# Sliding-window attention: the copy that widens the inverse softmax sums moves from VectorE to GpSimd

### Which function is being tuned?

```python
Q = (x @ Wq).reshape(B, T, KV_GROUPS, QG, D)      # T 1024, 4 groups of 4 heads, D 16
K = (x @ Wk).reshape(B, T, KV_GROUPS, D)
V = (x @ Wv).reshape(B, T, KV_GROUPS, D)
scores = jnp.einsum('btgqd,bsgd->bgqts', Q, K) / jnp.sqrt(jnp.float32(D))
allowed = (j <= i) & (i - j < SWA_SIZE)           # SWA_SIZE 128
scores = jnp.where(allowed[None, None, None], scores, NEG_INF)
p = jax.nn.softmax(scores, axis=-1)
att = jnp.einsum('bgqts,bsgd->btgqd', p, V).reshape(B, T, M)
return att @ Wo + bo
```

### What does the change do?

The copy rexp<-rsums leaves VectorE's instruction stream and becomes an instruction of GpSimd. There it stands between the select of the high part and that of the low part of a tile's fourth unit. The wait for the transposes of the tile before goes with it, and VectorE's reciprocal now waits until the copy of the tile before has read rsums.

```diff
+            def widen_sums(i):
+
+                if i:
+                    pool.wait_ge(s_rt, i)
+                pool.wait_ge(s_rd, i + 1)
+                pool.tensor_copy(rexp[:], rsums[:].rearrange("p g h -> p h g").unsqueeze(3).to_broadcast([P, QG, KV, GR]))\
+                    .then_inc(s_rexp, 1)
+
             def own_tile(j, k, first=False):
 
                 u, s = 8 * j + k, k % 2
                 if not (first and k < 2):
                     pool.wait_ge(s_av, u - 1)
                 for w, there in ((0, s_pah), (1, s_pal)):
+                    if w and u % 4 == 3:
+                        widen_sums(u // 4)
                     pool.wait_ge(there, u + 1)
                     pool.affine_select(out=pcur[:, s, w, :].rearrange("p (h q) -> p h q", h=QG),
                                        in_=pall[:, s, w, :].rearrange("p (h q) -> p h q", h=QG),
                                        compare_op=ALU.is_ge, fill=0.0, base=0,
                                        pattern=[[0, QG], [1, P]], channel_multiplier=-1).then_inc(s_pm, 1)
@@
             def invert_sums(i, k):
                 dve.wait_ge(s_exp[1], 4 * i + 4)
+                if not (isinstance(i, int) and i == 0):
+                    dve.wait_ge(s_rexp, i)
                 dve.reciprocal(rsums[:], psums[:, k, :, :]).then_inc(s_rd, 1)
-                if not (isinstance(i, int) and i == 0):
-                    dve.wait_ge(s_rt, i)
-                dve.wait_ge(s_rd, i + 1)
-                dve.tensor_copy(rexp[:], rsums[:].rearrange("p g h -> p h g").unsqueeze(3).to_broadcast([P, QG, KV, GR]))\
-                   .then_inc(s_rexp, 1)
```

### Where does the old version spend its time?

The page is one execution under the profiler, slowest core; times in us unless marked ns, Lnnn a source line. Parts: engine busy times, 40 slices in busy tenths (PEclk is TensorE's granted clock), DMA queues, the critical chain, the costliest instruction groups (busy, mean ns, idle before and its releaser), DMA issues.

```text
span 395.1 us, 6858 instructions
## 1 busy us (share of the span) xinstructions
PE 313.5 (79%) x1766; PEld 260.9 (66%) x1768; DVE 283.3 (72%) x733; ACT 195.2 (49%) x604; POOL 164.2 (42%) x212
## 2 busy tenths in 40 slices
PE   6798585788899948979999998579699079999920
PEld 2686455667799427857787886468578078999810
DVE  4877464697877188568999999795764827877726
ACT  2254135454556202668989887662542324555510
POOL 8237700066644204256665665460257000444430
PEclk9669868998999985998999999999769669999975
DMA  7879324022322240344454432910023240342237
GB/s 235 218 178 288 118 95 109 15 59 80 104 61 83 86 164 15 78 97 91 109 120 104 96 91 52 243 48 0 18 92 121 97 108 14 96 120 72 84 98 258
DMA packets 59877, 41.63 MB, mean 105 GB/s; under 512 B 28731, under 2 KB 54719, under 8 KB 59712
## 3 DMA queue, kind: packets, MB, share of 16 engines
q1 hardware_dynamic: 56096, 32.73, 31.2%
q0 software_dynamic: 3744, 8.47, 5.8%
HBM read 21.14 MB, written 13.60 MB: 88 GB/s over the span
## 4 chain that ended last, share of the span: by engine, by line
PE 41%; DVE 37%; ACT 7%; issue 6%; DMA 4%; another core or an unknown queue 4%; POOL 1%; DVEq 0%; POOLq 0%; ACTq 0%; SPq 0%
PE psum L912 21%; PE psum L1014 4%; ACT prob L824 4%; DVE x L1437 3%; DVE psum L1515 3%; DVE nmax L1518 3%; PE psum L953 2%; PE psum L1015 2%; PE psum L1002 2%; PE psum L980 2%; DMA yab<-y_dram 2%; DVE xa L1245 2%; DVE act_h L1375 2%; DVE bst L1226 2%
## 5 line engine op out<-in xcount | busy, mean ns | idle before, releaser
L551 POOL DMA_INDIRECT y_dram<-y,yi x46 | 46.9, 1019 | 104.5 <-DVE y L1431 100.4
L608 POOL TENSOR_SCALAR_AFFINE_SELECT pcur<-pall 128x512 fp32r<-128x512 f32 x64 | 42.0, 658 | 36.2 <-ACT pall L841 23.5
L824 ACT ACTIVATE prob<-psum,nmax 128x128 f32<-128x128 f32 x128 | 45.3, 367 | 12.3 <-DVE nmax L1518 12.0
L540 POOL DMA_INDIRECT xg_dram<-xa,idx x32 | 32.7, 1022 | 31.0 <-DVE idx L1344 22.1
L912 PE MATMUL psum<-guh,th 128*128 x92 | 34.1, 370 | 9.1 <-DVE tl L1410 8.6
L1014 PE MATMUL psum<-dnw,uh 128*128 x92 | 38.7, 442 | 0.4 <-DVE ul L1421 0.4
L700 ACT ACTIVATE sg<-psum 128x176 f32<-128x176 f32 x46 | 14.6, 318 | 36.2 <-PE psum L912 33.9
L912 PE MATMUL psum<-guh,tl 128*128 x92 | 30.1, 327 | 0.0
L912 PE MATMUL psum<-gul,th 128*128 x92 | 29.9, 325 | 0.0
L912 PE MATMUL psum<-shh,hh 128*128 128x256 f32 x48 | 15.9, 331 | 17.3 <-DVE hl L1379 16.5
L1141 PE MATMUL psum<-pall,vprev 128*128 128x512 f32 x64 | 23.7, 452 | 3.3 <-DVE pall L1560 1.6
(11 more groups left out here) (247 smaller groups left out, 970.9 us busy)
## 6 DMA issues: line engine op xcount, KB each, us to landing
xg<-xg_dram SPq DMA_DIRECT2D x46, 130.0 KB
yab<-y_dram SPq DMA_DIRECT2D x8, 512.0 KB, 5.0
qring<-qs SPq DMA_DIRECT2D x64, 64.0 KB, 2.0
xg_dram<-padrow SPq DMA_DIRECT2D x17, 130.0 KB
graw<-w_blocks SPq DMA_DIRECT2D x8, 256.0 KB, 3.5
kring<-keys SPq DMA_DIRECT2D x14, 128.0 KB, 2.4
wsm<-w_small SPq DMA_DIRECT2D x1, 1216.0 KB
sraw<-w_blocks SPq DMA_DIRECT2D x3, 384.0 KB, 6.9
```

The costliest lines, as they stand in the source:

```text
L540: pool.indirect_dma_start(xg_dram, bass.IndirectOffsetOnAxis(ap=idx[:, a, t:t + 1].bitcast(U32), axis=0), xa[:, t, :], None, bounds_check= ...
L551: pool.indirect_dma_start(y_dram, bass.IndirectOffsetOnAxis(ap=yi[:, s % YR:s % YR + 1].bitcast(U32), axis=0), y[:, s % YR, :], None, boun ...
L608: pool.affine_select(out=pcur[:, s, w, :].rearrange("p (h q) -> p h q", h=QG), in_=pall[:, s, w, :].rearrange("p (h q) -> p h q", h=QG), c ...
L824: i = act.activation(prob[:, s, h * P:(h + 1) * P], bank[2 * s + h // 2][:, lo:lo + P], ACT.Exp, bias=nmax[:, s, h:h + 1], accum_out=psums ...
```

### How fast was the old version?

| what | value |
|---|---|
| time, median of 3 runs | 397.19 us (397.15 to 401.28) |
| profiled execution: its own time, span | 397.16 us, 395.1 us |
| busy over the span: TensorE, VectorE, ScalarE, GpSimd | 79%, 72%, 49%, 42% |
| attention units in the trace | about 178 to 273 us |
| busy from 210 to 221 us: TensorE, VectorE, ScalarE, GpSimd | 10.84, 10.34, 9.49, 6.83 us |
| chain that ended last, whole span: TensorE, VectorE | 41%, 37% |

### Faster or slower?

Run time went up by 1.4%.

The changed kernel takes 404.36 us (median of 10 runs, 403.42 to 410.37), the kernel before 399.45 us beside it (median of 10). The ratio is 1.0136, 95% interval 1.0091 to 1.0182: slower by 5.4 us, between 3.6 and 7.3. The profiled execution took 404.67 us itself, with a span of 402.9 us. A few executions of any of these kernels are disturbed and longer; the ratios leave them out, the medians don't.

The account below looks back on a forecast made before the run. A cross-engine chain through VectorE's widening copy and TensorE was taken to end each attention tile. 5 + 0.9 (first tile) + 0.4 - 0.3 + 0.5 = +6.5 us on 397.2 gave 403.7 us, range 399.5 to 408.5.

Parts of the forecast that it names:

- the main term: Attention, tiles 1 to 4 and the last: rexp ready later on GpSimd, each losing 1.0 us, about 5 us.
- strongest rival: Attention: VectorE's work is the true limit, its gain soaks up rexp's delay; 391.5 us; faster by over 1%: 0.13.
- a tile's loss: Tiles 1 to 4 and the last: 0.3 us for the select's end plus 0.7 for the copy, 1.0 us each.
- The select's end 0.3 us behind the old date: GpSimd's first select of the last unit, shrunk to 0.64 us, ends at 218.96, after rexp's old 218.66.
- The copy was put at 0.7 us: The widening copy on GpSimd: estimated from its 0.66 us select of the same columns; 1.3 us at worst.
- a gain of 0.3 us in the sixth: Sixth tile: VectorE's own work with the last part's layernorm is the chain, so about 0.3 us is gained.
- a loss of 0.4 us in the seventh: Seventh tile: GpSimd's select was done early, so only about 0.4 us is lost.
- The 0.5 us for waits on one more engine: Added to the whole sum: waits on one more engine cost about 0.5 us.

Follow-up runs that it names:

- the repeat: The changed kernel, unaltered, run once more on the chip of the next run, with its own trace: 403.75 us, ratio 1.0121 to the kernel before.

### Why was the prediction right, and which terms were mis-sized?

The prediction was 403.7 us, slower by over 1%, and the change measured 404.36 us, 1.36% slower (interval 0.91% to 1.82%). The two times are nearer than the forecast deserves: 403.7 was the 397.2 us of three runs of the kernel before plus 6.5 us, and ten runs put that kernel at 399.45 us and the change at 5.4 us. The direction and the mechanism of the main term were right; the sizes came out by terms that made up for each other, as the next paragraphs say.

**The main cause** is the date at which TensorE gets the widened sums. In the kernel before, VectorE's copy is done right behind the reciprocal, and TensorE then runs transposes, values, projection and the next scores without a gap, for which VectorE waits. On GpSimd the copy waits for the end of the product's low part and for one select, and becomes ready later; the period of the third, fourth and fifth tiles grows from 10.3 or 10.5 to 11.0 us. Three measurements show it. With the changed kernel's copy put one select earlier on GpSimd, and nothing else changed, the time was 0.04% over before (-0.37% to 0.44%), the period 10.40 us. In a kernel in which VectorE kept its copy, and TensorE only had to wait for the end of a second copy on GpSimd, the time was 1.48% over before (interval 0.67% to 2.28%, four runs) and the period 11.26 us. Without that wait, the same second copy cost 0.14% (-0.38% to 0.66%; by the medians 2.6 us), with a period of 10.60 us.

**What VectorE gains is worth next to nothing here.** The prediction's strongest rival was that VectorE, 94% busy in that stretch, was the true limit, and that its 5.7 us of copies would come back as 391.5 us. The kernel that gave TensorE the same late date and left VectorE all its copies was no slower than the change within the intervals (1.48% against 1.36%). The trace after shows why: VectorE does its product and select earlier, then stands idle for up to 1.62 us in a tile, since ScalarE's next result is itself behind the late transposes. A nearly full engine was a link of the chain, and the chain found another link.

**The size of a tile's loss was taken too high, 1.0 us; it is 0.50 to 0.83 us, mostly about 0.7.** The step had three terms. The select's end 0.3 us behind the old date was right, with the select back at 0.64 us once no copy of VectorE ran beside it. The copy was put at 0.7 us; it is 0.61 us, and adds 0.57 us to the chain. Not in the sum at all was what comes back later. TensorE's values (0.69 us in the chain before, 0.47 us after) no longer wait for VectorE's low part, and GpSimd's first select of the next tile's last unit starts 9.75 us instead of 9.89 us behind the tile's transposes. That is 0.14 us: 0.3 + 0.57 - 0.14 = 0.73. In one tile of the kernel before the copy had taken 0.88 us instead of 0.66, and there the loss is only 0.50 us.

On the copy's own time, the Trainium skill, GPSIMD Engine Reference, section 3.1, says that bodies of at most two operations per element are bound by the read and write ports at 1.03 cycles per element, and gives about 2.6 for two inputs; at the page's 1.2 GHz that is an estimate of 440 ns for 512 elements, without the start of the instruction. The trace's 609 ns lies 170 ns above it, and what these are no run shows; it agrees with the page in that it is near the select's 635 ns, and far from the 1281 ns of GpSimd's two-input work of the same width.

**The sixth and seventh tile were taken the wrong way round.** Forecast were a gain of 0.3 us in the sixth, where VectorE's layernorm work was taken to be the chain, and a loss of 0.4 us in the seventh. Measured are +0.73 and -0.47 us: in the sixth, GpSimd's copy is again behind the product's low part, and TensorE waits 0.83 us for it; in the seventh VectorE's layernorm work is in the way, and its reciprocal starts 14.13 us behind the sixth tile's transposes instead of 15.06 us. That its relief from the copies is the reason is likely, but wasn't tested. In the first trace of the change the clock also stood at half for a part of this tile (0.50 from 254 to 257 us, 1.00 before the change); where it didn't, with the matmuls of zeros described below, the step was 15.18 instead of 15.41 us. Together the two tiles make +0.26 us, where +0.1 was forecast, so by luck the sum hardly suffered.

**The 0.5 us for waits on one more engine** isn't seen: in seven of the eight tiles the copy follows the select without a gap, and in the seventh it waits 0.28 us for the reciprocal. The term had no source, and no run shows it. The wait added to the reciprocal cost nothing that the trace shows.

**A term was missing: TensorE's clock.** The trace of the change shows TensorE waiting 3.66 us for the last tile's sums (2.79 us before), and then at half clock: work that took 4.55 us took 6.99 us, and 6.93 us in a second trace of the same kernel. Fourteen matmuls of zeros in that wait kept the clock at 1.00, the work took 4.53 us, and the kernel 0.24% more than before (-0.29% to 0.76%) instead of 1.21% (0.63% to 1.79%); these intervals overlap. That the change's longer wait is what lowers the clock isn't shown. In both traces of the changed kernel it fell 2.1 or 2.2 us into the wait, when TensorE had stood for less time than the 2.79 us of the kernel before. With the last tile's copy back on VectorE a trace shows half clock after 2.78 us of waiting (in the longest of that kernel's ten runs), with the extra copy on GpSimd the clock fell about half a microsecond behind a wait of 2.78 us, and with the copy one select earlier it stayed full after 3.05 us. So the kernel before may lose its clock at this place too, in executions of which there is no trace. The Trainium skill, TensorE: Matmul & The Clock Gate, section "What's actually happening", says that the gate opens and closes by how busy the array has been recently. By that rule, idle time before the last transposes risks half speed behind them, and the two traces of the changed kernel agree, with 2.4 us, as does the one with the matmuls of zeros, at full speed.

**The sum.** The traces give 4.4 us for the later dates and 2.4 us for the clock, 6.9 us together; measured are 5.4 us (3.6 to 7.3) and, in the repeat, 4.8 us (2.5 to 7.2). The forecast of 6.5 us was near the traces' sum by luck: tiles counted too high (about 1.6 us, and 0.5 us for waits) stood in for the clock's 2.4 us. What stays open: with the clock held up, the kernel should still be 4.4 us over before by the dates of its tiles, while its ratio allows at most 3.0 us. How often the kernel before loses its clock at that place wasn't measured. That the later layers give some of the delay back isn't seen: from the layernorm's transposes to the end the traces of the two kernels and of the six experiments take 123.6 to 127.1 us, 124.3 us in the kernel before and 127.1 and 124.9 us in the two of the changed kernel.

### What carries over to other kernels?

Before moving work from a full engine to an idle one, read three dates from the timeline: when the result is ready now, when the new engine is through with what its program order puts in front, and who waits for the result. If the consumer starts at once today, the relieved engine's time is worth nothing until the chain leaves that consumer, and one instruction of order on the new engine (here a select of 0.64 us ahead of the copy or behind it) can decide between a loss of 1.4% and none within the noise. Look also at TensorE's granted clock behind each of its long waits; here fourteen matmuls without use in the wait were cheaper, in the traces, than the half speed. And take more than one trace before a clock that fell is put down to a change.

### What did the runs show of the hardware?

Where VectorE's 128x512 fp32 copy met GpSimd's two-input work, it ended 0.3 us behind it, however early it had started. VectorE's timelines of the kernel before, three tiles:

```profile
217.78 0.88 DVE L1569 COPY rexp<-rsums 128x512 f32<-128x512 f32 x1
...
255.49 0.43 DVE L1569 COPY rexp<-rsums 128x512 f32<-128x512 f32 x1
...
264.80 1.36 DVE L1569 COPY rexp<-rsums 128x512 f32<-128x512 f32 x1
```

and GpSimd's low part of the product in the first and the last of these:

```profile
217.08 1.29 POOL L617 TENSOR_TENSOR ol<-att,oh 128x512 fp32r<-128x512 f32 x1
...
264.61 1.26 POOL L617 TENSOR_TENSOR ol<-att,oh 128x512 fp32r<-128x512 f32 x1
```

With GpSimd idle (255.49) the copy takes 0.43 us. Where it starts 0.6 us ahead of the end of GpSimd's instruction (at 218.37) it takes 0.88, and where it starts 1.1 us ahead of that end (at 265.87), 1.36 us: it ends 0.29 us behind the end in both. In the tiles with 0.65 or 0.66 us the overlap is 0.4 us, and the end again 0.3 us behind. GpSimd pays as well: its select, which starts before VectorE's copy has ended, takes 0.80 to 0.83 us instead of 0.64. In the changed kernel, where it meets no copy of VectorE, the first select of each tile's last unit is at 0.63 or 0.64 us. So part of what looked like the copy's length on VectorE was GpSimd's instruction beside it.

The Trainium skill, GPSIMD Engine Reference, section 1, says that GpSimd's SBUF interfaces are shared with VectorE and contended for by VectorE's two-port modes and its two-input instructions. The Trainium skill, VectorE: DVE Perf Modes, section "The perf-mode tier table", has the fp32 copy at twice the regular rate, and its section "Mode 2×_2P" says that this mode takes both read ports. The copy's 0.43 us alone, against 0.69 us for VectorE's reduction of the same width, and its late end beside GpSimd's instruction agree with both. That the two-input instructions of VectorE would suffer too isn't seen here; those that run beside GpSimd in these rows, such as the low part of the probabilities at 0.68 us, read one input from PSUM.
